# Second attention: key tiles of a query chunk summed in six groups instead of five

**Profiler page.** How to read it: one execution, slowest core, us unless ns; L and a number is a source line. 1 busy time by engine, 2 the same in 40 slices (tenths; PEclk the granted TensorE clock), 3 DMA queues, 4 the chain that set the end, 5 groups by cost and what they waited for, 6 DMA issues and landing times. The chain is left out here.

```text
span 4637.5 us, 61810 instructions
## 1 busy us (share of the span) xinstructions
PE 4223.7 (91%) x20704; PEld 1949.5 (42%) x20704; DVE 3268.5 (70%) x3958; ACT 2632.5 (57%) x3261; POOL 361.0 (8%) x272
## 2 busy tenths in 40 slices
PE   6997999997899799999689979999969997999997
PEld 3443444443444344444344434444434443444434
DVE  1365899994436589999344658999934465899996
ACT  1124788881312488888131348888813134888883
POOL 1002000001300200000130020000013002000002
PEclk9899999997999999999799999999979998999997
DMA  1002000001000200000100020000010002000000
GB/s 50 0 1 46 24 15 14 9 8 34 20 0 1 56 13 15 15 8 8 34 19 0 1 60 11 14 15 8 8 34 19 0 1 62 13 9 15 8 8 19
DMA packets 75777, 80.37 MB, mean 17 GB/s; under 512 B 12688, under 2 KB 56880, under 8 KB 75440
## 3 DMA queue, kind: packets, MB, share of 16 engines
q1 hardware_dynamic: 75440, 76.07, 6.6%
HBM read 17.30 MB, written 8.39 MB: 6 GB/s over the span
## 5 line engine op out<-in xcount | busy, mean ns | idle before, releaser
L687 ACT ACTIVATE prob<-ps 128x1024 f32<-128x1024 f32 x2048 | 1943.6, 1033 | 356.0 <-PE ps L1438 350.7
L1037 DVE TENSOR_TENSOR psums<-psums,prob 128x2048 f32<-128x2048 f32 x704 | 1605.4, 2280 | 29.0 <-ACT prob L687 2.0
L1438 PE MATMUL ps<-qst,kst 97*128 97x512 f32 x4096 | 1201.4, 423 | 26.7 <-DMA qst<-hi 20.5
L1438 PEld LDWEIGHTS ps<-qst,kst 97*128 97x128 f32 x4096 | 705.9, 190 | 795.0 <-ACT prob L687 635.4
L1448 PE MATMUL ps<-prob,v 128*32 128x512 f32 x8192 | 1018.8, 601 | 3.9 <-ACT prob L687 3.9
L1244 PE MATMUL ps<-c,w 128*128 128x512 f32 x1152 | 566.7, 612 | 29.3 <-SPq L465 28.6
L625 ACT ACTIVATE prob<-ps 128x1024 f32<-128x1024 f32 x288 | 288.9, 1023 | 490.7 <-PE ps L1293 490.4
L1033 DVE TENSOR_TENSOR psums<-prob 128x2048 f32<-128x2048 f32 x160 | 366.4, 2290 | 175.5 <-ACT prob L687 175.5
L830 DVE TENSOR_REDUCE mx<-ps 128x1 f32<-128x512 f32 x448 | 302.5, 689 | 171.0 <-PE ps L1271 168.9
L1448 PEld LDWEIGHTS ps<-prob,v 128*32 128x32 f32 x8192 | 197.4, 108 | 460.4 <-issue 344.8
L1271 PE MATMUL ps<-k,q 128*128 128x512 f32 (+2 forms) x576 | 343.9, 612 | 31.8 <-DVE mx L830 20.4
(11 more groups left out here) (153 smaller groups left out, 2917.7 us busy)
## 6 DMA issues: line engine op xcount, KB each, us to landing
kst<-prob SPq DMA_DIRECT2D x192, 128.0 KB, 2.4
qst<-hi SPq DMA_DIRECT2D x256, 64.0 KB, 2.0
prob<-in_x SPq DMA_DIRECT2D x16, 512.0 KB, 6.0
qst<-lo SPq DMA_DIRECT2D x128, 64.0 KB, 2.0
out<-work SPq DMA_DIRECT2D x32, 256.0 KB, 2.3
w<-in_L_conv_W SPq DMA_DIRECT2D x4, 1152.0 KB, 9.0
w<-in_L_conv_W SPq DMA_DIRECT2D x4, 576.0 KB, 7.6
ew<-in_L_ffn_expert_w SPq DMA_DIRECT2D x1, 512.0 KB
```

Source lines behind the costliest of these rows:

```text
L687: act.activation(prob[:, kt % RING, 2 * h2:2 * h2 + 2, :], ps[:, bank:bank + 2, :], ACT.Exp, scale=float(P) ** -0.5).then_inc(s_e1, 1)
L1037: dve.tensor_tensor(group, group, prob[:, kt % RING, :, :], ALU.add).then_inc(s_sum, 1)
L1438: last = mm(ps[:, bank + i, :], kst[0:97, h, P * kt:P * kt + P], qst[0:97, c % 2, h, :], start=True, stop=True)
```

**Timings so far.**

| what | before |
|---|---|
| median of 3 runs | 4636.37 us (4625.22 to 4640.71) |
| profiled execution: own time, span | 4639.26 us, 4637.5 us |
| TensorE matmul busy | 4223.7 us (91%) |
| VectorE busy | 3268.5 us (70%) |
| ScalarE busy | 2632.5 us (57%) |
| L687, ScalarE exponentials of this attention | 2048, 1943.6 us busy |
| L1033 and L1037, VectorE additions | 160 and 704, 366.4 and 1605.4 us busy |
| L1438, scores | 4096, 1201.4 us busy |
| L1448, values | 8192, 1018.8 us busy |
| L1458, multiplication of `psums` with ones | 1280 records, 167.4 us busy |

**Task.**

```python
qkv = (x @ W_qkv + b_qkv).reshape(b, n, H, D, 3)      # b=4, n=4096, H=4, D=32
q, k, v = ...
scores = jnp.einsum('bhnd,bhmd->bhnm', q, k) * scale
att = jax.nn.softmax(scores, axis=-1)
out = jnp.einsum('bhnm,bhmd->bhnd', att, v)
out = jnp.transpose(out, (0, 2, 1, 3)).reshape(b, n, e)
return out @ W_proj + b_proj
```

**Change tried.** The boundaries of the groups are moved, and there are six groups of 7, 6, 5, 5, 5 and 4 key tiles, where there were five of 8, 6, 6, 6 and 6. `GROUPS1` goes from 5 to 6 and `SUMS1`, the additions per chunk, from 27 to 26; `SUM_CREDIT` follows from them and goes from 4 to 3.

```diff
-GROUP_AT = [0, 8, 14, 20, 26, T]
+GROUP_AT = [0, 7, 13, 18, 23, 28, T]
```

**Forecast.** TensorE was taken to set the pace of the second attention; 32 more group sums, 21 to 33 us and taken as 25 us, on about 4637 us gave 4661 us, range 4648 to 4671 us.

**Effect.** Run time went up by 0.97%.

| kernel | median | range, runs |
|---|---|---|
| before | 4637.38 us | 4625.22 to 4640.71, 4 |
| changed | 4679.74 us | 4678.05 to 4683.02, 4 |

The ratio is 1.0097, 95% interval 1.0078 to 1.0116: the change makes the kernel 42 us slower, where 25 us had been forecast. On the chip of a later experiment the same two kernels stood at 4673.99 and 4644.82 us, ratio 1.0059 (1.0037 to 1.0080), so 29 us.

What follows compares the result with a forecast made beforehand.

Steps and rivals of the forecast that it cites:

- VectorE's saving is off the path: Second attention: one VectorE addition of four banks fewer per query chunk (27 become 26) only makes existing slack larger.
- A sum costs less than its busy time: TensorE in the second attention: a group sum has 1.05 us busy time, 0.67 us remains, some 0.3 us is absorbed.
- floor: Likely least cost of the added group sums on TensorE: 32 x 0.67 = 21 us.
- score loads that wait for ScalarE anyway: TensorE's score weight loads wait for ScalarE to free a bank; some 0.3 us of a sum is absorbed there.
- The rival, ScalarE as the true limit: Second attention: ScalarE's exponentials and bank releases limit, extra sums fill waits, about 4637 us; chance within 0.3% 0.12.
- the end of the stage was put at nothing: End of the second attention: no cost of its own was forecast beyond the 32 added sums, 21 to 33 us.
- ceiling: Most the 32 added group sums on TensorE could cost, by busy time: 31 to 33 us.

**Why the prediction failed on size and held on direction.**

**The main cause.** The change is slower because it gives TensorE, which sets the pace of the second attention, one more group sum per chunk: eight more matmul records in each of 32 chunks. With only these matmuls added, and VectorE's five groups and 27 additions left as they were, the kernel took 4668.0 us against 4644.9, 23 us more. The spacing of the chunks (from one projection to the next) says the same: 71.96 us before, 72.70 us changed, 72.68 us with TensorE's matmuls alone, and 0.74 x 32 = 24 us.

**VectorE's saving is off the path: right.** VectorE was busy 68 us less, and the time did not fall. Its waits for the exponentials at a group's second tile grew from 36.2 to 54.8 us in 550 us.

**A sum costs less than its busy time: right.** The busy time of a group was 1.05 us. Two of TensorE's steps (six score matmuls each, and their values) took 6.89 us with a sum and 6.20 without, and 0.74 us per chunk remained; the prediction had 0.67 as floor and took 25 us in all, or 0.78 us per sum. It put the rest down to score loads that wait for ScalarE anyway. In these steps that is part of it: the score matmuls behind take 1.83 us without a sum and 1.67 us with one. The other part is overlap with the records before and behind, as the next matmuls start 0.97 us after the sum's start.

**The rival, ScalarE as the true limit: wrong.** Then the spacing would have stayed at 71.96 us.

**The step that failed: the end of the stage was put at nothing.** The prediction priced a sum as the same everywhere, 21 to 33 us for all 32, and had no term for the stage's last step. But the new boundary at key tile 28 puts the fifth sum directly in front of the jump out of the branch for small scores, and lets VectorE's additions for the last group end later. In three of four images the time from the last scores to the last projection, the stage end, went from 11.1 us to 14.1 to 14.7 us, and in the fourth from 11.3 to 11.8. With 0.74 us each for the added sum taken off, the interval that ends with the last projection cost 10.1 - 4 x 0.74 = 7 us more over four images.

**The part that is spread, and not the change.** The attention stage as a whole grew by 32 us, which is still inside the 33 us that the prediction had as its ceiling, though made up otherwise: 24 us are the sums, 7 us the stage's ends, and 1 us lies before the first projection of image 4. The other 9.4 us of the 41.6 between the first two spans lie outside the attention stage, where the program's work is unchanged. 4.6 us of it are the router's matmuls of image 4, which ran at a granted clock of 0.50 in the changed kernel and 0.72 before. These parts took 2306 us in the first trace of before, 2316 in that of the changed kernel and 2312 in its second, and 2318 and 2309 us in two kernels that had the sums of before and only unused or one-element matmuls added. I count them as spread, not as an effect. On another chip the same two kernels were 29 us apart, and the prediction's range spans 12 to 35 us over the kernel before. So the missing term moved the result by 7 us, and the spread, which the range left out, carried it past the upper bound of 4671 us.

**What the stage end waits for.** The last matmuls of the stage, the values of two key tiles and the last sum, stand behind the jump, and the last sum needs two things: TensorE must be done with those values, and VectorE with its last addition. Times here are counted from the start of the last scores.

First, the code. In all 40 stage ends of the ten traces, the first values behind the jump started 1.4 to 1.9 us after the block of code that the jump leads to had come. Before the change the block was asked for at about 0.4 us, and in images 1 to 3 the values began at about 3 us. That cost nothing, because VectorE's last addition was done only at 5.7 us and the last sum began at 5.8. Image 4 of the kernel before shows it: its block took 1.92 us, its values began at 3.79 us, in two other kernels with the same five groups at 2.75 us, and all three stage ends were 11.33 us. The profile puts the wait in front of these values down to ScalarE, but the last exponentials were done at 2.8 us.

Second, what the change did to it. Behind a sum the block is asked for at about 2.1 us or later. If it comes alone and in about 1 us, the values begin at 4.5 to 4.6 us and are just done when VectorE's last addition is, now at 6.3 us; the stage end is then 11.6 to 11.8 us, 0.4 to 0.6 us more than before. If the next block in program order is asked for less than about 1 us earlier, the jump's block takes 1.8 to 2.2 us in the changed kernel, the values begin at 5.5 to 6.0 us, and TensorE is on the path. Code blocks asked for within 1.02 us of another are slow throughout: the ten traces hold 1907 blocks, the 15 such ones took 1.8 to 2.5 us, and of all others only two took more than 1.6. Here is the DMA view of the changed kernel, 0.3 us per slice from 1050 us on, last scores at 1052.97; the two 55s at 1054.2 and 1055.1 us are the two blocks:

```profile
GB/s 0 0 0 0 0 0 0 0 0 0 0 0 0 0 55 0 0 55 0 0 0 0 0 27 0 0 0 0 0 0 0 55 0 0 0 0 0 0 0 0
```

Third, what follows the wait. In images 1 and 2 of the changed kernel the clock fell to its lower level (0.54 of full speed from 2220.7 to 2224.0 us), and the 24 matmuls behind the jump that take 2.9 us at full clock and without a pause took 5.0 and 4.3. In image 3 the granted clock stayed at 1.00 and they still took 4.0 us: the last sum was broken in two, and its second half began 1.4 us after the next code block had come (in the view of image 1 above that block is the 55 at 1059.3 us). PE's timeline of image 3:

```profile
3385.79 1.92 PE L1448 MATMUL ps<-prob,v 128*32 128x512 f32 x16 [2.81 <-issue]
3387.53 1.03 PE L1458 MATMUL ps<-psums,ones 128*32 128x512 f32 x4
3388.78 1.05 PE L1458 MATMUL ps<-psums,ones 128*32 128x512 f32 x4 [0.22 <-issue]
```

**The experiments on it.** With the last boundary at key tile 27 (no sum in front of the jump, VectorE done at 5.5 us) and the branch's end moved by 120 instructions (no other block just before), six groups had ends of 10.9 us in all images and cost 22 us. With only the first, the ends were 12.8 to 13.7 us in three images; with only the second, 13.8, 13.8, 11.6 and 11.8. Moving only the code behind the branch, so that the jump lands elsewhere in its block, did not help (14.0, 11.6, 14.7, 17.6 us). The page "Runtime: NRT & Kernel Launch" of the Trainium skill, section "Instruction fetch mechanics", says that code comes in blocks of 16 KiB and that a taken branch whose target is not at hand waits for its block. The trace agrees: 192 packets of 3.15 MB on the queue for code are 16.4 KB each, and the wait stands exactly at the jump. The same section says that the cost of passing from one block to the next is mostly hidden. That holds within the chunks here, where matmuls were busy 99.82 us of 100 in the changed kernel; it does not hold behind the jump, as the broken sum of image 3 shows.

**What stays open.** Why two code blocks asked for within 1 us delay the second was not settled, nor why the clock fell behind some of the waits and not behind others. The same instructions gave ends of 13.8 us in two images and 11.6 in the third when the branch's end was moved: the jump's block took 1.4 to 1.5 us instead of 0.9 to 1.0, which accounts for 0.5 us, and the fallen clock came with it. No run has the boundary at 28 with its sum at another place, so the shares of VectorE's later end and of the late jump in the 0.4 to 0.6 us are not told apart.

**What to carry to other kernels.**

Where one engine is busy without a gap and the others wait for it, work taken from another engine was worth nothing here, and work given to it cost about 70% of its busy time; the spacing of a repeated mark, here one projection per chunk, prices it to a few hundredths of a microsecond. Look also at what a change puts last before a branch, a loop end or a stage end: a delay that was hidden there comes out when it outlasts the wait that hid it. To find that wait, compare two images or runs in which the delay differs and the end does not. Before a difference of some tenths of a per cent is explained in full, subtract the parts of the program where nothing changed.

**What the runs showed of the hardware that was not expected.**

- From the request of the jump's block of code to TensorE's first matmul it took as long as the block (0.9 to 1.5 us alone) and 1.4 to 1.9 us more. With a sum in front of the jump that left TensorE idle for 1.5 to 2.1 us, and with or without a sum for 2.4 to 2.9 us when another block was asked for less than 1 us before. The jump's block then took 1.8 to 2.4 us to arrive.
- A wait of 2.05 us or more in front of the values behind the jump was followed by the lower clock in 11 of 14 cases (16 matmuls in 3.4 us instead of 1.92) and not in the other three (2.35, 2.61 and 2.81 us). Behind waits of up to 1.60 us in front of them it stayed at 1.00 until the last sum was done.
- Adding matmuls to a branch that is never executed made no difference to the time (1.0002, 0.9991 to 1.0013).
